# Zero fill in the first pass, row writes in one block, eight tiles combined and eight summed

## The edit

- The zero fill is issued after unit 8 of the first pass, instead of after unit 24 at its end.
- The row writes of the first group go out as one row of 20; before, half of them stood behind 11 expert blocks. The last 23 of the 64 expert blocks stand behind them.
- The first group's slots are computed one unit earlier, its gates inside the second pass.
- Eight tiles are combined on VectorE and eight summed on TensorE (before ten and six). The gathers of the last six tiles go into room of their own in `W`, as do the results of the last eight; `zplace` gives the first eight five places, three of which are used twice.
- The output stores are issued by SyncE, each for itself, not by ScalarE one tile later.

```diff
-            o = (i - TA) * 1024 + k * 128
+            o = (i - ND) * 256 + k * 128
...
+        def gplace(i, k):
+
+            if i < TA:
+                return (g1b, g2b)[k][i % 2][:, :]
+            return W[i - TA][:, k * 1024:(k + 1) * 1024]
+
+        def zplace(i):
+
+            if i >= ND:
+                return W[i - ND][:, 4096:6144].bitcast(F32)
+            if i in (4, 6):
+                return X1[:, (i - 2) * 1024:i * 1024].bitcast(F32)
+            return z[(0, 1, 2, 0, None, 1, None, 2)[i]][:, :]
...
-            for ec in range(7):
+            for ec in range(4):
                 g.wait_ge(pe_r, NF + 2 * ec + 2)
                 behind(ec)
             g.wait_ge(d_zero, 16)
             g.wait_ge(slot_done, 1)
             g.wait_ge(x1_done, TA)
-            scatter(range(0, 5), d_scA)
+            scatter(range(TA), d_scA)
+            g.wait_ge(pe_r, NU - 1)
+            for ec in range(4, 7):
+                behind(ec)
+            expert(7, range(4))
             g.wait_ge(pe_r, NU)
             behind(7)
-            expert(7)
-            scatter(range(5, TA), d_scA)
+            expert(7, range(4, 8))
             g.wait_ge(slot_done, 2)
             g.wait_ge(x1_done, TT)
             scatter(range(TA, TT), d_scB)
...
-                if t - 2 >= TA:
...
-                elif t >= 2:
+                if 2 <= t < TA:
                     g.wait_ge(z_done, t - 1)
-                for k, (dst, s) in enumerate(((g1b, d_g1), (g2b, d_g2))):
+                for k in range(2):
                     g.indirect_dma_start(
-                        out=dst[t % 2][:], out_offset=None, in_=ys_d[0:(ATILES if t < TA else NT) * 128, :],
+                        out=gplace(t, k), out_offset=None, in_=ys_d[0:(ATILES if t < TA else NT) * 128, :],
                         in_offset=bass.IndirectOffsetOnAxis(ap=slot[:, k * TT + t:k * TT + t + 1], axis=0)
-                    ).then_inc(s[t % 2], 16)
+                    ).then_inc((d_g1, d_g2)[k][t % 2] if t < TA else d_gt[t - TA], 16)
...
             unit(NF + 9)
-            unit(NF + 10)
+            unit(NF + 10, (0,))
             rank(0)
+            unit(NF + 10, (1, 2))
...
-                if 12 <= j < 20:
+                if 12 <= j < 12 + ND:
                     bias(j - 12)
-                if 21 <= j < 21 + TA - 8:
-                    bias(j - 13)
-            for i in range(TA, TT):
+            for i in range(ND, TT):
                 total(i)
...
-                v.wait_ge(attn_done, (NF + 11, NU)[grp])
...
+            def offsets(grp):
+                nt, et, te_, per_tile, per_exp = views(grp)
+                tt(et(rca), et(lg), per_tile(mx1), ALU.subtract).then_inc(dl_done, 1)
+
...
-                tt(et(rca), et(lg), per_tile(mx1), ALU.subtract).then_inc(dl_done, 1)
                 v.wait_ge(ex_done, grp + 1)
...
             def combine(i):
-                zt = z[i % 3]
-                if i >= 3:
-                    v.wait_ge(d_out[i % 3], 16 * (i // 3))
+                zt = zplace(i)
+                if i in (3, 5, 7):
+                    v.wait_ge(d_out[{3: 0, 5: 1, 7: 2}[i]], 16)
                 if i == 0:
...
             top2(0, (1,))
             unit(NF + 9)
+            slots(0)
             unit(NF + 10)
-            slots(0)
-            for u in range(NF + 11, NU):
+            offsets(0)
+            unit(NF + 11)
+            unit(NF + 12)
+            gates(0)
+            for u in range(NF + 13, NU):
                 unit(u)
             for i in range(TA, TT):
                 norm(i)
-            gates(0)
             v.wait_ge(pe_rt, TT)
             top2(1)
             slots(1)
+            offsets(1)
             gates(1)
-            for i in range(TA):
+            for i in range(ND):
                 bias(i)
-            for i in range(TA):
+            for i in range(ND):
                 combine(i)
-            for i in range(TA, TT):
-                diagonals(i)
-            for i in range(TA, TT):
-                v.wait_ge(pe_sum, i - TA + 1)
-                moments(pr[(i - TA) % 3], i, mv2, neg2, ln2_done)
+                if 2 <= i < 6:
+                    diagonals(ND + 2 * i - 4)
+                    diagonals(ND + 2 * i - 3)
+            for i in range(ND, TT):
+                v.wait_ge(pe_sum, i - ND + 1)
+                moments(pr[(i - ND) % 3], i, mv2, neg2, ln2_done)
 
...
-            def store(i):
-                s.wait_ge(o_done, i + 1)
-                s.dma_start(out=out[i * 128:(i + 1) * 128, :], in_=z[i % 3][:]).then_inc(d_out[i % 3], 16)
-
             def final(i):
                 s.wait_ge(ln2_done, i + 1)
                 scale_shift(i, mv2, neg2, rs2, nm2)
-                if i >= TA:
-                    s.wait_ge(d_out[i % 3], 16 * (i // 3))
-                s.activation(out=z[i % 3][:], in_=z[i % 3][:] if i < TA else pr[(i - TA) % 3][:, :], func=AF.Identity,
+                s.activation(out=zplace(i), in_=zplace(i) if i < ND else pr[(i - ND) % 3][:, :], func=AF.Identity,
                              scale=rs2[:, i:i + 1], bias=nm2[:, i:i + 1]).then_inc(o_done, 1)
-                if i:
-                    store(i - 1)
...
-            s.wait_ge(zero_done, 1)
-            s.dma_start(out=xs_d[EARLY * 128:NT * 128, :].rearrange("(j p) d -> p j d", p=128),
-                        in_=bass.AP(X1, 15 * 1024, [[TT * 1024, 128], [0, NT - EARLY], [1, 1024]])
-                        ).then_inc(d_zero, 16)
+                if u == 8:
+                    s.wait_ge(zero_done, 1)
+                    s.dma_start(out=xs_d[EARLY * 128:NT * 128, :].rearrange("(j p) d -> p j d", p=128),
+                                in_=bass.AP(X1, 15 * 1024, [[TT * 1024, 128], [0, NT - EARLY], [1, 1024]])
+                                ).then_inc(d_zero, 16)
...
             for u in range(NF + 8, NU):
                 vcopy(u)
+                if u == NF + 12:
+                    ex(0)
                 rgate(u)
...
-                if j in (31, 32, 33, 35, 36, 37):
+                if j in (32, 33, 35, 36, 38):
                     final(nf)
...
+            def store(i):
+                sy.wait_ge(o_done, i + 1)
+                sy.dma_start(out=out[i * 128:(i + 1) * 128, :],
+                             in_=zplace(i)).then_inc(d_out[i] if i < ND else d_outT, 16)
+
...
-            for i in range(3):
-                sy.wait_ge(d_out[i], 16 * len(range(i, TT, 3)))
+                if j in (33, 34, 36, 37):
+                    store(ns)
+                    ns += 1
+            for i in range(ns, TT):
+                store(i)
+            for i in range(ND):
+                sy.wait_ge(d_out[i], 16)
+            sy.wait_ge(d_outT, 16 * (TT - ND))
```

More of the change, by code:

```diff
@@ L19 @@
 TA = 10
+ND = 8
 CHUNKS = ((0, 4), (4, 3), (7, 3), (10, 3), (13, 3))
@@ L162, in build_nc @@
         d_g2 = [sem(f"d_g2_{i}") for i in range(2)]
-        d_out = [sem(f"d_out{i}") for i in range(3)]
+        d_gt = [sem(f"d_gt{i}") for i in range(TB)]
+        d_out = [sem(f"d_out{i}") for i in range(ND)]
+        d_outT = sem("d_outT")
         zero_done = sem("zero_done")
@@ L284, in _ @@
                         g.wait_ge(d_ys[i], 16 * len(range(i, NT, 3)))
-                if t - 2 >= TA:
-                    g.wait_ge(pe_sum, t - 1 - TA)
-                elif t >= 2:
+                if 2 <= t < TA:
                     g.wait_ge(z_done, t - 1)
-                for k, (dst, s) in enumerate(((g1b, d_g1), (g2b, d_g2))):
+                for k in range(2):
                     g.indirect_dma_start(
-                        out=dst[t % 2][:], out_offset=None, in_=ys_d[0:(ATILES if t < TA else NT) * 128, :],
+                        out=gplace(t, k), out_offset=None, in_=ys_d[0:(ATILES if t < TA else NT) * 128, :],
                         in_offset=bass.IndirectOffsetOnAxis(ap=slot[:, k * TT + t:k * TT + t + 1], axis=0)
-                    ).then_inc(s[t % 2], 16)
+                    ).then_inc((d_g1, d_g2)[k][t % 2] if t < TA else d_gt[t - TA], 16)
         @block.tensor
@@ L429, in total @@
             def total(i):
-                t.wait_ge(dg_done, i - TA + 1)
+                t.wait_ge(dg_done, i - ND + 1)
                 t.wait_ge(gT_ev, 2)
-                if i < TA + 3:
-                    t.wait_ge(yb_ev, NT - 2 + i - TA)
+                if i < ND + 3:
+                    t.wait_ge(yb_ev, NT - 2 + i - ND)
                 else:
                     t.wait_ge(o_done, i - 2)
-                ps = pr[(i - TA) % 3]
+                ps = pr[(i - ND) % 3]
                 for h in range(2):
@@ L442, in total @@
                     t.matmul(ps[:, hs], gT[:, i % 8 * 128:(i % 8 + 1) * 128], bexb[:, hs], start=False, stop=False)
[L443 to L450, removed]
+                for k in range(2):
+                    if i < TA:
+                        t.wait_ge((d_g1, d_g2)[k][i % 2], 16 * (i // 2 + 1))
+                    elif k == 0:
+                        t.wait_ge(d_gt[i - TA], 32)
```

(20 more changed lines are left out.)

## What the kernel has to compute

```python
k, v = x @ Wk.T, x @ Wv.T
r = sigmoid(x @ Wr.T)
# over the tokens: wkv = state + exp(time_first) * (k*v)
#                  state = exp(-exp(time_decay)) * state + k*v
x = layernorm(x + (r * wkv) @ Wo.T)
w = softmax(x @ W_router.T + b_router); keep the largest 2 of 8
y = sum over experts of w_e * (x @ W_e.T + b_e)
out = layernorm(x + y)          # x: 8 x 2048 x 1024, f32
```

## Where the time went without the edit

| What | before |
|---|---|
| Median of 3 runs | 562.2 us |
| Profiled execution | 560.52 us |
| Span of the slowest core in it | 558.8 us |
| Spans of the 8 cores | 538.8 to 558.8 us |
| TensorE busy | 419.1 us (75%) |
| VectorE busy | 251.0 us (45%) |
| ScalarE busy | 206.9 us (37%) |
| GpSimd busy | 123.7 us (22%) |

### Its profile

One profiled execution on the slowest core, in us unless ns is written; L12 is line 12 of the kernel. 1 busy time (PEld: TensorE's weight loads), 2 busy tenths in 40 slices (PEclk: granted clock), 3 DMA queues, 4 the chain that ended last, 5 costly groups with the idle time before them and its releaser, 6 DMA issues.

```text
span 558.8 us, 8024 instructions; the slowest of 8 cores (538.8 to 558.8 us)
## 1 busy us (share of the span) xinstructions
PE 419.1 (75%) x2186; PEld 200.4 (36%) x2186; DVE 251.0 (45%) x472; ACT 206.9 (37%) x351; POOL 123.7 (22%) x184
## 2 busy tenths in 40 slices
PE   1799999999000499999695479969799999960184
PEld 0245555555000155555352244423233444420010
DVE  1266766774000367667764342501132105377742
ACT  1244554454100155674243253202222323634444
POOL 9950000006000001101158500160000004233340
PEclk9999999999655599999797887997899999995575
DMA  7999999908999217256357986793665569987675
GB/s 101 158 171 166 160 157 186 148 2 168 234 216 276 75 67 168 79 131 114 57 147 163 203 265 122 167 275 94 133 130 135 115 152 244 182 239 256 191 218 232
DMA packets 77112, 90.75 MB, mean 162 GB/s; under 512 B 45704, under 2 KB 47752, under 8 KB 77072
## 3 DMA queue, kind: packets, MB, share of 16 engines
q0 software_dynamic: 21888, 46.18, 44.9%
q1 hardware_dynamic: 49536, 28.86, 22.0%
q10 hardware_dynamic: 5648, 15.21, 7.4%
HBM read 75.58 MB, written 33.82 MB: 196 GB/s over the span
## 4 chain that ended last, share of the span: by engine, by line
PE 54%; DMA 12%; DVE 11%; another core or an unknown queue 9%; issue 6%; POOL 5%; ACT 2%; DVEq 0%; ACTq 0%; SPq 0%; POOLq 0%
PE psP L314 23%; PE pr L391 21%; PE psY L335 5%; DMA W<-xh 4%; DMA xs_d<-X,slot 3%; POOL xs_d L227 3%; DMA out<-z 2%; DMA xsT<-xs_d 2%; DVE z L725 2%; DVE z L720 2%; DVE bns L561 1%; DVE bns L562 1%; POOL W L216 1%; POOL W L207 1%
## 5 line engine op out<-in xcount | busy, mean ns | idle before, releaser
L314 PE MATMUL psP<-W 128*128 128x384 bf16 (+1 forms) x960 | 176.7, 345 | 22.0 <-DMA W<-wp 11.6
L391 PE MATMUL pr<-W,xsT 128*128 x624 | 145.9, 392 | 12.5 <-DMA xsT<-xs_d 6.6
L314 PEld LDWEIGHTS psP<-W 128*128 128x128 bf16 x960 | 93.7, 99 | 99.8 <-issue 32.9
L391 PEld LDWEIGHTS pr<-W,xsT 128*128 128x128 bf16 x624 | 61.6, 100 | 93.9 <-issue 29.9
L216 POOL DMA_DIRECT2D W<-we x64 | 34.4, 682 | 229.8 <-PE psP L314 229.8
L848 ACT CAST yb<-pr 128x1024 bf16<-128x1024 f32 x39 | 39.3, 1011 | 104.2 <-PE pr L391 84.2
L335 PE MATMUL psY<-wob,X 128*128 128x512 bf16 x160 | 38.8, 398 | 48.9 <-DVE xr L529 48.9
L529 DVE TENSOR_TENSOR kv<-psP,vb 128x384 f32<-128x384 f32 (+1 forms) x40 | 23.4, 584 | 73.5 <-DMA xs_d<-X 48.6
L820 ACT ACTIVATE th<-psP 128x384 f32<-128x384 f32 (+1 forms) x40 | 20.5, 512 | 95.7 <-PE psP L314 93.9
L290 POOL DMA_INDIRECT g1b<-ys_d,slot x16 | 15.3, 955 | 134.9 <-DMA ys_d<-yb 84.5
L827 ACT ACTIVATE lnv<-mv,eps 128x1 f32<-128x1 f32 x32 | 9.4, 295 | 95.0 <-DVE neg L525 91.4
(11 more groups left out here) (138 smaller groups left out, 370.7 us busy)
## 6 DMA issues: line engine op xcount, KB each, us to landing
W<-we POOLq DMA_DIRECT2D x64, 256.0 KB, 31.9
ys_d<-yb SPq DMA_DIRECT2D x39, 256.0 KB
xr<-xt SPq DMA_DIRECT2D x16, 512.0 KB, 6.0
out<-z ACTq DMA_DIRECT2D x16, 512.0 KB
xs_d<-X ACTq DMA_DIRECT2D x1, 6656.0 KB, 55.0
W<-wp POOLq DMA_DIRECT2D x24, 256.0 KB, 29.8
W<-xh POOLq DMA_DIRECT2D x16, 192.0 KB, 36.4
wob<-wo POOLq DMA_DIRECT2D x1, 2048.0 KB, 55.0
```

The costliest lines, as they stand in the source:

```text
L314: ins = t.matmul(psP[n % 4][:, 0:CHUNKS[c][1] * 128], wcol(ec, kind, dc), xcol(c, dc), start=(dc == 0), stop=(dc == DC - 1))
L391: ins = t.matmul(ps[:, h * 512:(h + 1) * 512], xsT[j % NX][:, dc * 128:(dc + 1) * 128], W[dc][:, bass.ds(col + 512 if h else col, 512)], s ...
```

## On the chip

Change in run time: -8.7%.

The changed kernel takes 514.81 us (median of 4 runs, 512.12 to 523.14) against 563.65 us before (median of 4). The ratio is 0.9131, with a 95% interval of 0.9032 to 0.9231: faster by 8.7%, some 49 us. The profiled execution took 512.91 us; its slowest core spans 511.3 us, the eight cores 494.6 to 511.3 us.

A forecast was written before the change was run, and what follows sets the result against it. The prediction took one DMA, the 6,656 KB zero fill that keeps TensorE waiting 48.93 us, to bound the kernel around the first change. Sum: 562 - 47 + 2 - 13 = 504 us, range 489 to 520.

The forecast's parts named there:

- 47 us off for the zero fill: Before the second output projection: fill issued after unit 8 lands near 136 us, removing TensorE's 48.93 us wait; 47 us off.
- 2 us on ahead of the expert stage: Start of the expert stage: near 289 us after the 47 us shift, with 2 us added for late blocks.
- 13 us off behind it: Behind the expert stage: fewer combined tiles, more sums, gathers running ahead and looser stores together take 13 us off.
- The fear on the other side: First pass: fill delays projection operands and output weights by 48.93 us, late blocks hold TensorE 5 more; about 567, slower 0.02.
- 35 to 40 us for these blocks: Ahead of the expert stage: the 23 late expert blocks should take some 35 to 40 us from the second pass's end.
- 10 us off for two tiles fewer to combine: VectorE's combining behind the expert stage: tiles take about 5.0 us each, so two fewer give 10 us.
- 8 on for two more sums: TensorE's sums at the kernel's end: two more sums cost about 8 us.
- the 11 us for gathers and stores: End of the kernel: gathers run ahead and the ring of stores is loosened, the remainder of the 13 us taken off.

## Afterwards

### Why the prediction was right in direction, and where its sum was off

The forecast was 504 us with a range of 489 to 520, and the kernel takes 514.8. Its sum had three terms: 47 us off for the zero fill, 2 us on ahead of the expert stage, 13 us off behind it.

**The zero fill: right, and the main cause of the outcome.** The forecast read the wait of 48.93 us in front of the second output projection as a wait for one 6,656 KB store, whose source VectorE was about to overwrite, and put the fill's landing near 136 us if it is issued after unit 8. It landed at 126.4 us, and that projection starts 46.7 us earlier in the mean of four cores. With this one edit alone in the kernel before, the time went from 565.1 to 510.17 us; with the fill alone put back in the changed kernel it was 560.14 us in one run, and the wait 49.25 us. So the gain is the fill's, and the other parts together give nothing that these times show.

The fear on the other side, that the fill would hold back the operands of the first pass, did not come true: between 66 and 112 us the DMA engines' share was 1.02 without it, and with it they moved 228 GB/s instead of 162 while TensorE stayed busy for all of the 46 us. (The forecast's figure for that side, about 567 us, is 562 + 5 and leaves out its own 13 us for the end of the kernel; with them it would be about 554.) The Trainium skill, "DMA: Bandwidth & Descriptors", section "Issuing engines are not separate DMA queues", states that DMAs from any issuing engine run on the same 16 engines and interleave. The trace agrees that the loads paid something: the output weights landed 62.7 us after their issue in the mean of the eight cores, instead of 53.9.

**Ahead of the expert stage: the step that was mis-sized.** The change sends the row writes of the first ten tiles ahead of the last expert blocks (pieces of the experts' weights). The forecast counted 35 to 40 us for these blocks, from the end of the second pass, and added 2 us. The stretch from the second output projection to the first expert matmul became 7.3 us longer (145.9 to 153.2), and on the slowest core the stage began at 296.46 us, not near 291. Two things were left out. The blocks stand behind 20 row writes on GpSimd, so the first went out at 250.75 us, while the second pass's last matmuls were done near 245. And their issue, over 10 us, comes before the last landing of 34.37 us and not inside it. With GpSimd's order alone put back, nine of these blocks went out between 205 and 232 us, ahead of the row writes; the stretch was 145.1 us and the kernel took 503 us. In the changed kernel the row writes did move forward as forecast, but the first expert matmul waits for all 64 blocks, so their early landing bought nothing. Between 204 and 256 us, meanwhile, the DMA share was low. These are windows of the changed kernel on core 7; the columns are the stretch, the busy time of TensorE, weight load, VectorE, ScalarE and GpSimd with their instructions, the granted clock, the DMA share and GB/s:
```profile
204.00:256.00 52.00, 38.98 (x193) 19.64 (x191) 30.90 (x74) 15.72 (x32) 26.95 (x30) 0.84 0.40 119
256.00:294.00 38.00, 21.27 (x147) 11.08 (x145) 17.10 (x30) 17.17 (x29) 5.47 (x11) 0.84 1.06 176
```
The blocks were held back while the DMA share was 0.40, and then queued at 1.06.

**Behind the expert stage: the other mis-sized term.** The change combines eight tiles on VectorE instead of ten and sums eight on TensorE instead of six. The forecast took 10 us off for two tiles fewer to combine, put 8 on for two more sums, and took another 11 off for gathers that run ahead and stores that wait less. From the end of the expert stage to the end, 59.4 us became 56.4, and with the old end put back into the changed kernel it was 58.4: the part gives 2 to 3 us by the stages, not 13. By the eight cores' timelines the combining took 49.0 us instead of 57.3, so 8 us of the 10 came. The time from its end to the last sum grew from 26.7 to 32.9 us, by 6 of the 8. That leaves 2 us, so the step that failed is the 11 us for gathers and stores: next to nothing of it is seen. A wait for a store is still in the chain, 6.07 us where it was 13.17. Once the first sum has its rows, the gathers run ahead of the sums, as forecast, but that buys little. Of the changed kernel on core 7, with the columns as above, the end of the expert stage, the wait for the first rows and the middle of the sums:
```profile
441.00:453.00 12.00, 12.00 (x57) 5.45 (x56) 6.66 (x12) 6.19 (x11) 1.92 (x2) 1.00 0.86 290
453.00:468.00 15.00, 1.46 (x6) 0.28 (x4) 13.52 (x27) 7.14 (x14) 5.73 (x6) 0.60 0.77 237
...
481.00:492.00 11.00, 10.49 (x23) 2.48 (x23) 1.95 (x5) 2.03 (x5) 4.47 (x5) 0.50 0.93 296
```
TensorE is busy for 10.49 us of 11.00 at a granted clock of 0.50, the lower of its two levels, 1.2 GHz, after 15 us in which it had almost nothing to do; just before, at full work, the clock was 1.00. So in this window the sums are TensorE's own time, at about 4 us each. The Trainium skill, "TensorE: Matmul & The Clock Gate", section "Part 1: The HAM clock gate", states that the default is the throttled state and that activity releases it. The trace agrees on the fall, with 0.60 in the 15 us of little work; it does not bear out the release here, where the profile counts TensorE busy for 10.49 us of 11.00 and the clock stays at 0.50. Nor is the clock shown to be the whole of it. With idle matmuls added to keep TensorE busy, the clock in this stretch was 0.75 to 0.88 by core, and the time from the first gathered row to the last sum fell from 35.4 to 27.7 us on one core but did not change in the mean of eight (33.2 and 33.0): the added matmuls take 8 to 10 us of it themselves, and one core had a wait of 12.21 us whose end the profile doesn't name. What holds the sums back beside the clock stays open.

Two errors of one sign, 5 us ahead of the expert stage and 10 us behind it, add up to 15 us. The total is less off, 11 us, and by luck: the forecast had no change in the expert stage, and on cores 0 to 3 it was 7 us shorter than in the profiled execution before (157.6 and 150.3), which is not shown to be the change's doing. On cores without the waits of the last section it took 151.4 us before and 150.3 after.

### What to carry to other kernels

Look for the one transfer whose source somebody is about to overwrite: a long wait of a compute engine may be for a store's read, and moving the issue of that store can be worth more than any reordering behind it. A DMA share near 1 doesn't say that another transfer will not fit, as 228 GB/s in place of 162 show here; how many GB/s move there, beside what the same engines reach elsewhere, says more. Where a stage waits for all of a set, here all 64 blocks, getting some of them out sooner helps only if the last one comes sooner.

### What the hardware showed beside that

While the row writes went out, engines stood still for waits whose end the profile can't name (it prints "remote"). Of the changed kernel, three rows of the timeline on core 7:
```profile
241.45 0.56 DVE L546 TENSOR_TENSOR kv<-psP,vb 128x384 f32<-128x384 f32 x1 [5.73 <-remote]
...
250.23 0.49 ACT L845 ACTIVATE th<-psP 128x384 f32<-128x384 f32 x1 [15.74 <-remote]
...
250.75 1.71 POOL L233 DMA_DIRECT2D W<-we  x3 [4.22 <-remote]
```
The kernel has no exchange between cores. ScalarE had such a wait there, 8.7 to 16.0 us long, on cores 4 to 7 of the changed kernel, and again inside the expert stage, the longest 9.0 to 11.8 us on each of them; cores 0 to 3, the other die, had none above 3 us in the whole execution. In the profiled execution of the kernel before it was the other way round: cores 0 to 3 had them (7.4 to 11.8 us), cores 4 to 7 none above 3 us. With the idle matmuls added to the changed kernel they were on cores 0 to 3 again (10.5 to 16.1 us ahead of the stage on three of them). So they do not come with the change.

They do not explain the late start of the expert stage. GpSimd's wait of 4.22 us held the late blocks on core 7, but cores 0 to 3, where the blocks go out right behind the row writes, start the stage at 294.9 us in the mean, and cores 4 to 7 at 293.9. The expert stage itself was longer where they were: 157.6 us in the mean of those cores and 151.4 in the others before, 155.3 and 150.3 in the changed kernel. That the waits make this difference is not shown.

Between 234 and 250 us the queue that the page calls "instruction" moved one packet of 0.02 MB on core 7, beside the row writes. That would fit an engine that waits for its next instructions behind that traffic, but no run here was made to show it. The Trainium skill, "Runtime: NRT & Kernel Launch", section "Instruction fetch mechanics", states that each sequencer fetches its next block through a DMA queue of its own while it works on the current one.
